# An audio tower on one core: new order strings for five engines, and the convolution's product terms stacked on 128 rows

## The chip, the core and the metric

The kernel runs on one core of a Trainium2 chip. The metric is the time of one launch in microseconds of device time; a smaller number is better. Each comparison is made on the same chip.

## What is computed

The input x has 64 sequences of 256 positions with 80 channels. Each step below adds to h, and `norm` is a layer normalization over the 128 features of a position.

```python
h = conv(x)                      # 5 taps, 80 -> 128, bias, relu, batch normalization over all 64*252 positions
h = h + softmax_attention(norm(h))        # 8 heads of 16, a band of width 5 gets 0.1 added to its scores
h = h + top2_experts(norm(h))             # 8 experts, 128 -> 256 -> 128, gelu, softmax gate, best two
h = h + linear_attention(norm(h))         # 8 heads, elu+1 features of 16, values of 64, causal running sums
h = h + causal_and_experts(norm(h))       # causal softmax attention with 2 heads of 64, then 8 experts
                                          # 128 -> 512 -> 128, gelu by tanh, all eight weighted by a softmax gate
```

All in float32. The convolution is

```python
g = x[:, vi[:, None] + ctx[None, :], :].reshape(64, 252, 5 * 80)
y = relu(einsum('blk,ok->blo', g, W) + b)
```

## The kernel before

**Numbers in two parts.** TensorE multiplies float16 here. A float32 number is cast to float16 (`hi`), and what is left of it is cast too (`lo`). A product is three matmuls, hi·hi, lo·hi and hi·lo, by the helper `mm3` (L1358 to L1360), so most matmuls in the profile have one of these three lines.

**Units of work.** Two sequences make a pair: 2 x 252 positions, 504 columns. There are 32 pairs, called p. A layer of experts works in chunks of 128 hidden features: 16 chunks for the first layer (kind 0) and 32 for the second (kind 1), so 48 chunks a pair. The upward product of a chunk (`hidden`) is three matmuls of 504 columns into PSUM bank `pf`, then a gelu on ScalarE (L935), a cast to `hid_hi` on VectorE (L1328) and a subtraction to `hid_lo` on GpSimd (L724). The downward product (`output`) is twelve matmuls of 128 columns a chunk; when an expert is complete, VectorE adds it to h with its gate (L1342, four instructions, semaphore `gated`), and PE may not write the next expert's sum before that.

**The convolution** is a stage of its own ahead of everything. For each pair SyncE loads the input, PE transposes it (`turn_input`, L1372, four transposes of 128 positions x 80 channels), ScalarE casts to `xf_hi` (L747), VectorE subtracts to `xf_lo` (L962), and PE does `taps`: five taps of three matmuls. All of them take 128 rows, of which 80 hold channels and 48 hold zeros. ScalarE applies the relu (L754), VectorE takes the statistics (L968), and SyncE stores the result in DRAM (`y_scratch`). Between these, the weights of all other layers arrive in eight pieces and are split by ScalarE (L740) and VectorE (L952). GpSimd builds constants (L623, L607). Order on PE: turn of pair p+1, taps of pair p. VectorE starts by splitting the tap weights (`low_of_piece(0)`), and PE waits for that.

**The rounds.** The rest is one unrolled program by `run_rounds`: a start, 30 equal middle rounds, and an end. A round r works on different pairs at once: `q`, queries and keys of the softmax attention of pair r+2; `a`, the softmax attention, first gate and its preparation of pair r+1; `l`, linear attention, causal attention and second gate of pair r; `h` and `o`, upward and downward products of the chunks of both expert layers. Each engine has its own program, and what stands after what on each engine is written down in a string: one letter is one step of that stream on that engine. `PE_ROUND` has 186 letters, `DVE_ROUND` 144, `ACT_ROUND` 116, `POOL_ROUND` 80, `SP_ROUND` 10; the strings `*_START` and `*_END` do the same for the start and the end. Engines wait for each other by semaphores. In `PE_START` the letter `w` is a filler, a matmul whose result nobody reads (L1787).

A few lines say what the strings do:

```python
def in_order(order, parts):
    for part in order:
        if part in parts:
            next(parts[part])
```

Names that the prediction uses: `row_max` and `causal_add` (L1285, L1290) are the mask and the maxima of the causal scores; L1305 scales probabilities; L1196 and L1199 make the feature map elu+1 of queries and then of keys in `fs1`, and PE transposes the mapped keys (L1573); `minus_max` (L1133) is the maximum of a head's softmax scores; L1122 adds the value bias of the softmax attention; L1435 transposes a normalized pair of the convolution's result, 128 x 126 float32.

## Time and profile before

| | us |
|---|---|
| median of 3 runs | 3990.13 |
| lowest and highest run | 3986.05, 3990.76 |
| the profiled execution | 3990.81 |
| its span | 3989.1 |
| PE busy | 3827.6 (96%) |
| PE weight loads | 2742.8 (69%) |
| DVE (VectorE) busy | 3155.2 (79%) |
| ACT (ScalarE) busy | 2855.2 (72%) |
| POOL (GpSimd) busy | 2782.1 (70%) |

The profile is of one execution. Busy time is the time in which an engine executed at least one instruction; waits on semaphores aren't busy. PE is TensorE's matmuls, whose records overlap, since one is some 0.2 us under way when the next starts; so a pause of PE between two groups is read from their starts. "<-" in a row of waits names whom the engine waited for last. Lines such as L1342 are lines of the kernel before; the changed kernel has other line numbers for the same code.

### The profile page before, as it was taken

What the parts mean: (1) busy time and instruction counts of PE and PEld (TensorE: products, weight loads), DVE (VectorE), ACT (ScalarE), POOL (GpSimd) and SP (SyncE); (2) the same over time, 40 slices, a digit from 0 to 9 for tenths busy, and PEclk for the clock granted to TensorE, in tenths of its full rate; (3) what the DMA queues carried; (4) which work ended last, traced back from release to release, by engine and by line L of the source; (5) the groups of instructions that cost most, each with busy time, mean ns of one, the idle gap of its engine ahead of it and who ended that gap; (6) DMA issues with size and microseconds to landing.
All of it is one profiled execution on the core that took longest, in us unless ns stands there. A gap on an engine that the chain in (4) does not pass through costs nothing.

```text
span 3989.1 us, 105187 instructions
## 1 busy us (share of the span) xinstructions
PE 3827.6 (96%) x41541; PEld 2742.8 (69%) x41541; DVE 3155.2 (79%) x8623; ACT 2855.2 (72%) x4958; POOL 2782.1 (70%) x2725
## 2 busy tenths in 40 slices
PE   9899999999999999999999999999999999999988
PEld 4356767777667777776777777677777767777766
DVE  4367888887888778888878788878878887888876
ACT  4257777777777777777777777777777777777764
POOL 2156777777767777776777777777777677777766
PEclk9999999999999999999999999999999999999999
DMA  6111110011111001111000111100111110011100
GB/s 181 55 30 30 33 33 17 22 30 30 33 33 32 18 20 33 30 33 33 26 24 20 30 33 33 33 17 23 29 30 33 33 33 18 20 33 30 30 17 7
DMA packets 137277, 127.71 MB, mean 32 GB/s; under 512 B 29008, under 2 KB 135568, under 8 KB 136784
## 3 DMA queue, kind: packets, MB, share of 16 engines
q1 hardware_dynamic: 136784, 120.97, 10.5%
q8 instruction: 329, 5.39, 0.6%
q14 instruction: 164, 1.34, 0.1%
HBM read 71.12 MB, written 49.55 MB: 30 GB/s over the span
## 4 chain that ended last, share of the span: by engine, by line
PE 71%; DVE 16%; ACT 6%; POOL 3%; issue 2%; DMA 1%; SPq 1%; ACTq 0%; DVEq 0%
PE pf L1358 12%; PE pf L1360 11%; PE pf L1359 11%; PE pa L1653 5%; DVE h L1342 4%; PE pa L1358 4%; PE pa L1359 4%; PE pa L1360 4%; PE pa L1503 3%; PE pa L1635 3%; DVE hid_hi L1328 3%; PE pa L1489 2%; ACT hid L935 2%; PE pa L1404 2%; PE pa L1465 2%
## 5 line engine op out<-in xcount | busy, mean ns | idle before, releaser
L724 POOL TENSOR_TENSOR hid_lo<-hid,hid_hi 128x504 f16<-128x504 f32 x1536 | 1805.5, 1192 | 822.5 <-DVE hid_hi L1328 822.5
L935 ACT ACTIVATE hid<-pf,vec 128x504 f32<-128x504 f32 x1536 | 1021.1, 680 | 447.9 <-PE pf L1360 407.2
L1358 PE MATMUL pf<-w_hi,hid_hi 128*126 128x128 f16 x6144 | 1127.4, 224 | 88.0 <-DVE h L1342 79.0
L1360 PE MATMUL pf<-w_hi,hid_lo 128*126 128x128 f16 x6144 | 1108.7, 221 | 0.0
L1359 PE MATMUL pf<-w_lo,hid_hi 128*126 128x128 f16 x6144 | 1108.5, 221 | 0.0
L1358 PEld LDWEIGHTS pf<-w_hi,hid_hi 128*126 128x126 f16 x6144 | 843.4, 137 | 239.5 <-DVE h L1342 161.2
L1359 PEld LDWEIGHTS pf<-w_lo,hid_hi 128*126 128x126 f16 x6144 | 845.1, 138 | 14.0 <-issue 0.2
L1360 PEld LDWEIGHTS pf<-w_hi,hid_lo 128*126 128x126 f16 x6144 | 846.8, 138 | 0.0
L1328 DVE CAST hid_hi<-hid 128x504 f16<-128x504 f32 x1536 | 765.6, 521 | 95.7 <-ACT hid L935 89.4
L1342 DVE SCALAR_TENSOR_TENSOR h<-pf,gates,h 126x128 f32<-126x128 f32 x2048 | 573.5, 342 | 144.7 <-PE pf L1360 141.7
L1358 PE MATMUL pf<-xf_hi,w_hi 128*128 128x504 f16 x1536 | 578.7, 377 | 16.9 <-ACT hid L935 16.1
L1360 PE MATMUL pf<-xf_hi,w_lo 128*128 128x504 f16 x1536 | 577.2, 376 | 0.0
L1359 PE MATMUL pf<-xf_lo,w_hi 128*128 128x504 f16 x1536 | 577.0, 376 | 0.0
L679 POOL TENSOR_TENSOR pt<-pt,band 126x262 f32<-126x262 f32 x512 | 356.8, 715 | 95.5 <-ACT pt L826 95.5
L826 ACT ACTIVATE pt<-pa 126x504 f32<-126x504 f32 x512 | 274.7, 588 | 99.4 <-PE pa L1489 92.4
L1133 DVE TENSOR_REDUCE minus_max<-pa 126x2 f16<-126x504 f32 x512 | 326.1, 676 | 11.7 <-PE pa L1465 10.2
L935 ACT ACT_TABLE_LOAD x218 | 279.7, 1283 | 3.9
L1231 DVE TENSOR_TENSOR fs<-pa,o 128x504 f32<-128x504 f32 x128 | 87.3, 682 | 237.6 <-PE pa L1653 237.4
L1360 PEld LDWEIGHTS pf<-xf_hi,w_lo 128*128 128x128 f16 x1536 | 149.6, 97 | 177.5 <-issue 0.5
L1240 DVE TENSOR_TENSOR pt<-pa,causal 126x504 f32<-126x504 f32 x256 | 173.6, 678 | 67.7 <-PE pa L1635 62.6
L647 POOL TENSOR_TENSOR rstd<-ve,minus_half 126x4 f32<-126x4 f32 x128 | 142.0, 1109 | 119.0 <-DVE ve L1020 119.0
L1358 PEld LDWEIGHTS pf<-xf_hi,w_hi 128*128 128x128 f16 x1536 | 155.2, 101 | 75.7 <-ACT hid L935 34.9
(239 smaller groups left out, 7731.5 us busy)
## 6 DMA issues: line engine op xcount, KB each, us to landing
qk_spread<-terms SPq DMA_DIRECT2D x224, 126.0 KB, 2.6
qk_spread<-terms SPq DMA_DIRECT2D x192, 63.0 KB, 2.3
y_scratch<-hid SPq DMA_DIRECT2D x32, 252.0 KB, 2.1
y_in<-y_scratch SPq DMA_DIRECT2D x32, 252.0 KB, 3.1
terms<-qk_hi SPq DMA_DIRECT2D x32, 252.0 KB, 2.4
terms<-qk_lo SPq DMA_DIRECT2D x32, 252.0 KB, 2.5
qk_spread<-terms SPq DMA_DIRECT2D x32, 252.0 KB
terms<-ot_hi SPq DMA_DIRECT2D x32, 252.0 KB, 2.4
```

The costliest lines, as they stand in the source:

```text
L679: nc.gpsimd.tensor_tensor(strip, strip, band[0:TILE], ALU.mult).then_inc(S0["p_band"], 1)
L724: nc.gpsimd.tensor_tensor(hid_lo[:, c % 8], hid[:, c % HIDS], hid_hi[:, c % 8], ALU.subtract).then_inc(hid_lo_done[c % 2], 1)
L826: nc.scalar.activation(pt[0][0:TILE, i % 8], pa0[0:TILE, i % 2, 0:TOK], ACT.Exp, scale=HEAD ** -0.5).then_inc(S0["p_exp"], 1)
L935: nc.scalar.activation(hid[:, c % HIDS], pf[:, c % 2, 0:TOK], func, bias=vec[:, bias:bias + 1]).then_inc(F["hid_ready"], 1)
L1133: nc.vector.tensor_reduce(minus_max[0:TILE, 2 * b:2 * b + 2, hd // 2, 64 * (hd % 2) + MAX_ROW], pa0[0:TILE, i % 3, 0:TOK].rearrange("p (t ...
L1240: nc.vector.tensor_tensor(pt[1][0:TILE, i % 4].rearrange("p (t q) -> p t q", t=4), pa1[0:TILE, 0, 0:TOK].rearrange("p (t q) -> p t q", t=4 ...
L1328: nc.vector.tensor_copy(hid_hi[:, c % 8], hid[:, c % HIDS]).then_inc(F["hid_hi_done"], 1)
L1342: last = nc.vector.scalar_tensor_tensor(h[0:TILE, i], pf[0:TILE, 2, i * D:(i + 1) * D], gates[0:TILE, kind, i, e:e + 1], h[0:TILE, i], ALU ...
L1358: nc.tensor.matmul(out, ah, bh, start=start, stop=False, skip_group_check=skip)
L1359: nc.tensor.matmul(out, ah, bl, start=False, stop=False, skip_group_check=skip)
L1360: return nc.tensor.matmul(out, al, bh, start=False, stop=stop, skip_group_check=skip)
L1653: last = nc.tensor.matmul(pa1[64 * odd:64 * odd + 64, 1, first:first + TILE], v1[0:TILE, 2 * b + kt, 4 * g + 2 * c + odd], factors[:, cols ...
```

## The change

It has two parts.

First, the convolution. The transposed input is laid on all 128 rows. `x_in` holds each position's 80 channels twice and the first 16 of them once more (`PERIODS` = 176 columns). GpSimd makes the copies (`double`, two instructions a pair). PE transposes two windows of 128 columns of it, one from column 0 into bank `pf` and one from column 48 (`SECOND`) into bank `pa1`. Of the first, rows 0 to 63 become the low halves and the others the high halves (`x_low_high`); of the second, rows 96 to 127 become the low halves (`x_high_low`). The tap weights are loaded in the same arrangement, in five pieces (`load_taps`), their high halves against the first and their low and high halves against the second. So one tap is two matmuls instead of three, with the same three products. The split of the weights' low halves goes from VectorE to GpSimd, in halves of a piece, and GpSimd's constants and the semaphore increments of the start are spread over the convolution. The first pair's input is loaded ahead of the tap weights.

Second, all order strings are new, except `SP_END`. `PE_START` has 178 fillers instead of 197; all other letters are as many as before. The instructions of a round are the same but for ScalarE's table loads, which are put in wherever the function changes: 405 before and 374 after in the whole program.

```diff
-POOL_ROUND = ("llhhhhhhhhllllhhahhaaaaaaaaaalaahhllhaalahahhlhhhhahhlhhlhhhhhhhhhhqhhhhhhhhhhhh")
+POOL_ROUND = ("llhhhhahhhllhllhhhaaaalaaaahhaalaahlahlaaahhlhhhhhhalhhhhhlhhhhhhhhhqhhhhhhhhhhh")
...
+        x_low_high, x_high_low = xf_hi, xf_lo
...
-        x_in = [pt[0][:, i] for i in range(4)]
+        pt0_flat = pt[0][:].rearrange("p c t -> p (c t)")
+        x_in = [pt0_flat[:, i * TILES * PERIODS:(i + 1) * TILES * PERIODS] for i in range(4)]
...
+            def load_taps():
+                taps = w_dram[:, 0:TAPS * D]
+                low_high, high_low = (staging[0][:, i * TAPS * D:(i + 1) * TAPS * D] for i in range(2))
+                for dst, first, last in ((low_high[0:CHANNELS], 0, CHANNELS), (low_high[CHANNELS:128], 0, SECOND),
+                                         (high_low[0:CHANNELS - SECOND], SECOND, CHANNELS),
+                                         (high_low[CHANNELS - SECOND:HIGH_ROWS], 0, LOW_ROWS),
+                                         (high_low[HIGH_ROWS:128], LOW_ROWS, LOW_ROWS + 128 - HIGH_ROWS)):
+                    sp.dma_start(dst, taps[first:last]).then_inc(w_loaded[0], 16)
...
-            load_piece(0)
             sp.wait_ge(started, 1)
             load_x(0, 0)
+            load_taps()
             load_x(0, 1)
             load_piece(1)
...
+            def double(k, u):
+                slot = k % 2 * 2 + u
+                tiles = x_in[slot].rearrange("p (t c) -> p t c", t=TILES)
+                pool.wait_ge(x_loaded[slot], n.plain((k // 2 + 1) * 32))
+                nc.gpsimd.tensor_copy(tiles[:, :, CHANNELS:2 * CHANNELS], tiles[:, :, 0:CHANNELS])
+                nc.gpsimd.tensor_copy(tiles[:, :, 2 * CHANNELS:PERIODS],
+                                      tiles[:, :, 0:PERIODS - 2 * CHANNELS]).then_inc(T["x_doubled"], 1)
+            def low_of_half_piece(i, half):
+                c = half_piece(i, half)
+                if half == 0:
+                    pool.wait_ge(w_hi_done, i + 1)
+                first = half * (PIECE // 2)
+                low = nc.gpsimd.tensor_tensor(w_lo[:, c], staging[i % 2][:, first:first + PIECE // 2], w_hi[:, c],
+                                              ALU.subtract)
+                if half == 1:
+                    low.then_inc(w_lo_done, 1)
...
+            double(0, 0)
+            double(0, 1)
+            double(1, 0)
+            double(1, 1)
+            for k in range(PAIRS // 2 - 1):
+                i = piece_split_at(k - 1) if k else None
+                if i is not None:
+                    low_of_half_piece(i, 0)
+                if k + 2 < PAIRS // 2:
+                    double(k + 2, 0)
+                if i is not None:
+                    low_of_half_piece(i, 1)
+                if k + 2 < PAIRS // 2:
+                    double(k + 2, 1)
+                constants(k)
+                for s in from_start[k::PAIRS // 2 - 1]:
+                    pool.sem_inc(s, START)
...
             def high_of_piece(i):
-                act.wait_ge(w_loaded[i % 2], 16 * (i // 2 + 1))
+                act.wait_ge(w_loaded[i % 2], 16 * (i // 2 + 1) + (1 - i % 2) * 16 * (TAP_LOADS - 1))
                 c = piece(i)
-                nc.scalar.copy(w_hi[:, c], staging[i % 2][:, 0:c.stop - c.start]).then_inc(w_hi_done, 1)
+                if i == 0:
+                    nc.scalar.copy(w_lo[:, 0:TAPS * D], staging[0][:, TAPS * D:2 * TAPS * D]).then_inc(w_hi_done, 1)
+                else:
+                    nc.scalar.copy(w_hi[:, c], staging[i % 2][:, 0:c.stop - c.start]).then_inc(w_hi_done, 1)
             def high_of_input(k, u):
                 p = k * 2 + u
-                act.wait_ge(T["x_turned"], n(p + 1))
+                act.wait_ge(T["x_turned"], n(2 * p + 1))
                 act.wait_ge(T["y_pre"], n(p - 1))
-                nc.scalar.copy(xf_hi[0:CHANNELS, u], pf[0:CHANNELS, u]).then_inc(T["x_hi_done"], 1)
+                nc.scalar.copy(x_low_high[:, u], pf[:, u]).then_inc(T["x_hi_done"], 1)
+                act.wait_ge(T["x_turned"], n(2 * p + 2))
+                nc.scalar.copy(x_high_low[:, u], pa1[:, u]).then_inc(T["x_hi_done"], 1)
...
+            def taps_of_weights():
+                taps = staging[0][:, TAPS * D:2 * TAPS * D]
+                dve.wait_ge(w_loaded[0], 16 * TAP_LOADS)
+                nc.vector.tensor_copy(w_hi[:, 0:TAPS * D], staging[0][:, 0:TAPS * D])
+                dve.wait_ge(w_hi_done, 1)
+                nc.vector.tensor_tensor(w_lo[0:HIGH_ROWS, 0:TAPS * D], taps[0:HIGH_ROWS], w_lo[0:HIGH_ROWS, 0:TAPS * D],
+                                        ALU.subtract).then_inc(bn_step, 1)
+                dve.wait_ge(bn_step, 1)
+                again = LOW_ROWS - SECOND
+                nc.vector.tensor_copy(w_lo[0:again, 0:TAPS * D], taps[0:again]).then_inc(w_lo_done, 1)
+            taps_of_weights()
             dve.wait_ge(started, 1)
             dve.wait_ge(ident_built, 1)
             def low_of_input(k, u):
                 p = k * 2 + u
-                dve.wait_ge(T["x_hi_done"], n(p + 1))
-                nc.vector.tensor_tensor(xf_lo[0:CHANNELS, u], pf[0:CHANNELS, u], xf_hi[0:CHANNELS, u],
-                                        ALU.subtract).then_inc(T["x_lo_done"], 1)
+                dve.wait_ge(T["x_hi_done"], n(2 * p + 1))
+                nc.vector.tensor_tensor(x_low_high[0:LOW_ROWS, u], pf[0:LOW_ROWS, u], x_low_high[0:LOW_ROWS, u],
+                                        ALU.subtract)
+                dve.wait_ge(T["x_hi_done"], n(2 * p + 2))
+                nc.vector.tensor_tensor(x_high_low[HIGH_ROWS:128, u], pa1[HIGH_ROWS:128, u],
+                                        x_high_low[HIGH_ROWS:128, u], ALU.subtract).then_inc(T["x_lo_done"], 1)
...
-                if piece_split_at(k) is not None:
-                    low_of_piece(piece_split_at(k))
...
             def turn_input(k, u):
                 p = k * 2 + u
                 slot = k % 2 * 2 + u
-                pe.wait_ge(x_loaded[slot], n.plain((k // 2 + 1) * 32))
+                pe.wait_ge(T["x_doubled"], n(p + 1))
                 pe.wait_ge(T["x_lo_done"], n(p - 1))
-                for i in range(4):
-                    last = nc.tensor.transpose(pf[0:CHANNELS, u, i * 128:(i + 1) * 128],
-                                               x_in[slot][:, i * CHANNELS:(i + 1) * CHANNELS], ident[:])
-                last.then_inc(T["x_turned"], 1)
+                for bank, first in ((pf, 0), (pa1, SECOND)):
+                    for i in range(TILES):
+                        at = i * PERIODS + first
+                        last = nc.tensor.transpose(bank[:, u, i * 128:(i + 1) * 128], x_in[slot][:, at:at + 128],
+                                                   ident[:])
+                    last.then_inc(T["x_turned"], 1)
             def taps(k, u):
                 p = k * 2 + u
                 pe.wait_ge(T["x_lo_done"], n(p + 1))
                 pe.wait_ge(T["y_ready"], n(p - 1))
+                out = pa0[:, u, 0:TOK].rearrange("p (b l) -> p b l", b=2)
                 for c in range(TAPS):
-                    xs = [v[:, u, :].rearrange("p (b l) -> p b l", b=2)[:, :, c:c + SEQ]
-                          for v in (xf_hi, xf_lo)]
-                    last = mm3(pa0[:, u, 0:TOK].rearrange("p (b l) -> p b l", b=2), W("tok", c * D, D),
-                               xs, c == 0, c == TAPS - 1)
+                    for x, w in ((x_low_high, w_hi), (x_high_low, w_lo)):
+                        last = nc.tensor.matmul(out, w[:, c * D:(c + 1) * D],
+                                                x[:, u, :].rearrange("p (b l) -> p b l", b=2)[:, :, c:c + SEQ],
+                                                start=c == 0 and w is w_hi, stop=c == TAPS - 1 and w is w_lo)
```

In the convolution, PE's program for one pair (transposes and the first taps) reads before

```order
L1372 MATMUL pf<-ident,pt 80x128 x8
L1358 MATMUL pa<-xf_hi,w_hi 128x504
L1359 MATMUL pa<-xf_lo,w_hi 128x504
L1360 MATMUL pa<-xf_hi,w_lo 128x504
L1358 MATMUL pa<-xf_hi,w_hi 128x504
L1359 MATMUL pa<-xf_lo,w_hi 128x504
L1360 MATMUL pa<-xf_hi,w_lo 128x504
```

and after the change, from the second turn on,

```order
L1461 MATMUL pf<-ident,pt 128x128 x4
L1461 MATMUL pa<-ident,pt 128x128 x4
L1472 MATMUL pa<-xf_hi,w_hi 128x504
L1472 MATMUL pa<-xf_lo,w_lo 128x504
L1472 MATMUL pa<-xf_hi,w_hi 128x504
L1472 MATMUL pa<-xf_lo,w_lo 128x504
```

The transposes have doubled and now take 128 columns each; a tap is two matmuls, one with `w_hi` and one with `w_lo`.

Place A is on VectorE, in a middle round where the causal scores of a pair and the first experts of another meet. Before, from one gated addition of an expert (L1342) over mask and maxima to the next:

```order
L1342 SCALAR_TENSOR_TENSOR h<-pf,gates,h 126x128 x4
L1328 CAST hid_hi<-hid 128x504 x2
L1285 TENSOR_TENSOR o<-pa,causal_add 126x378
L1290 TENSOR_REDUCE row_max<-o 126x1 x2
L1328 CAST hid_hi<-hid 128x504
L1342 SCALAR_TENSOR_TENSOR h<-pf,gates,h 126x128 x4
L1285 TENSOR_TENSOR o<-pa,causal_add 126x378
```

After (L1429 is the gated addition, L1372 and L1377 mask and maxima, L1384 a reciprocal of the sums):

```order
L1429 SCALAR_TENSOR_TENSOR h<-pf,gates,h 126x128 x4
L1372 TENSOR_TENSOR o<-pa,causal_add 126x378
L1377 TENSOR_REDUCE row_max<-o 126x1 x2
L1372 TENSOR_TENSOR o<-pa,causal_add 126x378
L1377 TENSOR_REDUCE row_max<-o 126x1 x2
L1429 SCALAR_TENSOR_TENSOR h<-pf,gates,h 126x128 x4
L1384 RECIPROCAL inv_sum<-row_sum 126x4
```

The casts of hidden chunks between the two gated additions have moved behind them, and the mask and maxima of the fourth score block stand ahead of the second addition.

Place B is on VectorE too, further on in the same round, from the low half of the linear attention's input (`xt_lo`) to the second feature map (the second pair of L1196 and L1199). Before:

```order
L1025 TENSOR_TENSOR xt_lo<-pa,xt_hi 128x504
L1328 CAST hid_hi<-hid 128x504
L1133 TENSOR_REDUCE minus_max<-pa 126x2 x2
L1328 CAST hid_hi<-hid 128x504
L1196 TENSOR_SCALAR o<-fs 128x504
L1199 SCALAR_TENSOR_TENSOR fs<-pa,o 128x504
L1203 CAST ot_hi<-fs 128x504
L1206 TENSOR_TENSOR ot_lo<-fs,ot_hi 128x504
L1196 TENSOR_SCALAR o<-fs 128x504
L1199 SCALAR_TENSOR_TENSOR fs<-pa,o 128x504
L1203 CAST ot_hi<-fs 128x504
```

After (L1220 is the maximum, L1283 and L1286 the feature map, L1429 the gated addition):

```order
L1112 TENSOR_TENSOR xt_lo<-pa,xt_hi 128x504
L1220 TENSOR_REDUCE minus_max<-pa 126x2
L1429 SCALAR_TENSOR_TENSOR h<-pf,gates,h 126x128 x4
L1220 TENSOR_REDUCE minus_max<-pa 126x2
L1283 TENSOR_SCALAR o<-fs 128x504
L1286 SCALAR_TENSOR_TENSOR fs<-pa,o 128x504
L1220 TENSOR_REDUCE minus_max<-pa 126x2
L1290 CAST ot_hi<-fs 128x504
L1293 TENSOR_TENSOR ot_lo<-fs,ot_hi 128x504
L1283 TENSOR_SCALAR o<-fs 128x504
L1286 SCALAR_TENSOR_TENSOR fs<-pa,o 128x504
L1290 CAST ot_hi<-fs 128x504
```

Two casts have left this stretch, and a gated addition and one more maximum have come into it; they stand ahead of the second map.

## Rows read from the trace of the kernel before

**Rows 1.** Windows: length, busy PE, PEld, DVE, ACT, POOL (x count), clock, DMA share, GB/s.

```profile
12.00:125.00 113.00, 113.00 (x591) 59.00 (x589) 55.31 (x70) 48.58 (x70) 21.24 (x26) 1.00 0.55 166
125.00:350.00 225.00, 196.27 (x1641) 113.24 (x1640) 135.66 (x385) 108.17 (x198) 98.26 (x106) 0.95 0.10 29
350.07:3749.60 3399.53, 3295.07 (x36917) 2409.63 (x36915) 2792.24 (x7744) 2550.77 (x4437) 2495.98 (x2436) 1.00 0.10 28
3749.60:3989.00 239.40, 217.68 (x2382) 158.17 (x2379) 170.39 (x424) 144.95 (x252) 163.98 (x149) 0.99 0.06 16
```

**Rows 2.** Who waited for whom on PE: us in total, times, longest us.

```profile
PE pf L1358 <- DVE h L1342: 79.0, 66, 2.1
```

**Rows 3.** Timeline of SP's queue: the output stores of two rounds, 10 apart in number.

```profile
1005.12 0.83 SPq L500 DMA_DIRECT2D out<-h  x2
...
1122.34 0.83 SPq L500 DMA_DIRECT2D out<-h  x2
```

**Rows 4.** Timeline of PE in the convolution: start, us, instruction; the last is 29 pairs on.

```profile
13.18 0.60 PE L1372 MATMUL pf<-ident,pt 128*80 128x128 f32 x4
13.62 0.38 PE L1358 MATMUL pa<-xf_hi,w_hi 128*128 128x504 f16 x1
...
118.57 0.60 PE L1372 MATMUL pf<-ident,pt 128*80 128x128 f32 x4
```

**Rows 5.** Groups by shape, convolution (0 to 125): busy us, mean ns, idle before.

```profile
L754 ACT ACTIVATE hid<-pa,vec 128x504 f32<-128x504 f32 x31 | 21.1, 680 | 62.5 <-PE pa L1360 62.5
...
L962 DVE TENSOR_TENSOR xf_lo<-pf,xf_hi 80x512 f16<-80x512 f32 x32 | 21.5, 671 | 6.4 <-ACT xf_hi L747 6.4
```

**Rows 6.** Groups by shape of POOL, whole span: a copy and a subtraction.

```profile
L691 POOL COPY h<-h 126x512 f32<-126x512 f32 x32 | 19.6, 611 | 1.4 <-DVE h L1342 1.4
...
L724 POOL TENSOR_TENSOR hid_lo<-hid,hid_hi 128x504 f16<-128x504 f32 x1536 | 1805.5, 1192 | 822.5 <-DVE hid_hi L1328 822.5
```

**Rows 7.** Timeline of the first microseconds, all engines and SP's queue.

```profile
0.81 0.42 SPq L453 DMA_DIRECT2D v<-in_weights  x1
...
3.90 0.72 ACT L740 CAST w_hi<-v 128x640 f16<-128x640 f32 x1 [1.82 <-DMA v<-in_weights]
...
5.70 1.90 PE L1372 MATMUL pf<-ident,pt 128*80 128x128 f32 x8 [5.70 <-DVE w_lo L952]
8.38 0.60 PE L1358 MATMUL pa<-xf_hi,w_hi 128*128 128x504 f16 x1 [0.78 <-DVE xf_lo L962]
```

**Rows 8.** Timeline of DVE at place A of one round.

```profile
1007.87 1.12 DVE L1342 SCALAR_TENSOR_TENSOR h<-pf,gates,h 126x128 f32<-126x128 f32 x4
1008.90 0.74 DVE L1328 CAST hid_hi<-hid 128x504 f16<-128x504 f32 x2
1009.56 0.54 DVE L1285 TENSOR_TENSOR o<-pa,causal_add 126x378 f32<-126x378 f32 x1
...
1010.66 1.36 DVE L1328 CAST hid_hi<-hid 128x504 f16<-128x504 f32 x1
1011.95 1.11 DVE L1342 SCALAR_TENSOR_TENSOR h<-pf,gates,h 126x128 f32<-126x128 f32 x4
```

**Rows 9.** Timeline of PE at place A: last matmul ahead of the wait, next, a transpose.

```profile
1010.89 0.38 PE L1360 MATMUL pf<-xf_hi,w_lo 128*128 128x504 f16 x1
1013.11 0.27 PE L1358 MATMUL pf<-w_hi,hid_hi 128*126 128x128 f16 x1 [1.84 <-DVE h L1342]
...
1013.85 0.61 PE L1435 MATMUL pa<-ident,pt 128*126 128x128 f32 x4
```

**Rows 10.** Timeline of DVE at place B of the same round.

```profile
1045.83 0.68 DVE L1025 TENSOR_TENSOR xt_lo<-pa,xt_hi 128x504 f16<-128x504 f32 x1 [0.29 <-ACT xt_hi L778]
...
1046.76 1.27 DVE L1133 TENSOR_REDUCE minus_max<-pa 126x2 f16<-126x504 f32 x2
...
1051.81 0.42 DVE L1203 CAST ot_hi<-fs 128x504 f16<-128x504 f32 x1
```

**Rows 11.** Groups by line of ACT: a table load.

```profile
L792 ACT ACT_TABLE_LOAD x62 | 79.5, 1283 | 1.1
```

140 lines of the change are left out of this document (78 added, 62 removed).

## The prediction

> **What bounds the kernel now.** I read the busy times by stretch first, then who waits for whom on PE, then the timelines of the two spots where the change has something to say. PE is busy for all of the convolution, for 3295.07 of the 3399.53 us of 29 rounds, and for 196.27 of 225.00 us and 217.68 of 239.40 us of the stretches ahead of and behind them, and its granted clock is 1.00 in the first two named and 0.95 at worst [rows 1]. No other engine passes 83% anywhere. So what counts is PE's own work, and the idle time that is left between: 104.5 us in the rounds, 28.7 us in the start, 21.7 us in the end. The longest wait on PE is for the gated additions on DVE (L1342), 79.0 us in 66 waits [rows 2]. One round lasts 1122.34 - 1005.12 = 117.22 us [rows 3], so 0.01 us in one round is 0.3 us in the whole.
>
> The sum is made against the profiled execution, 3990.81 us (span 3989.1 and 1.7 around it). It is 0.7 us above the median of the three timed runs, so both stand for the same time. About 0.2%, 8 us, can be told from no change.
>
> **The convolution.** A pair of sequences takes (118.57 - 13.18) / 29 = 3.634 us on PE, with nothing between [rows 4]. Of that four transposes take 13.62 - 13.18 = 0.44, so 15 matmuls take 3.19, or 0.213 each. The change makes it ten matmuls and eight transposes, now of 128 columns of input instead of 80. The trace has a transpose with a full stationary side, L1435: four of them last 0.61 us, against 0.60 for the four of L1372 [rows 4, 9], so I take 0.11 us again. A pair then takes 10 x 0.213 + 8 x 0.11 = 3.01 us, 0.62 less; over 31 steps from pair to pair that is **-19.2 us**.
>
> Does something else become the bound there? ACT gets a second cast of the same width: three instructions of at most 0.68 us per pair [rows 5], 2.0 of 3.01 us, and every fourth pair a piece of the weights. DVE has two subtractions of 0.67 [rows 5] and the statistics, about 2.0, and loses the low halves of the weights. These go to POOL, idle so far: two copies per pair, of 320 and 64 numbers a partition, against 0.61 us for 512 [rows 6], so about 0.4 + 0.2, and two subtractions of 913 numbers per four pairs, each 1.19 x 913/504 = 2.16 [rows 6]. That is 6.7 us per four pairs, with the constants and the semaphores of the start about 9 to 10 of PE's 12.0. It fits on average; the input is loaded about three pairs ahead, so an uneven pair is covered too. The chain transposes, cast, cast, subtraction, subtraction is 0.44 + 4 x 0.7 = 3.2 us with its last part behind other work, and one more turn and one more set of taps, 3.9 us, lie over it. If that cover is gone the gain shrinks by what is late. I keep zero extra, and bound it by no gain at all (3.634 stays).
>
> The beginning costs. Before, the tap weights are the first load (0.81), landed and cast at 3.90, and PE starts at 5.70, its matmuls at 8.38 [rows 7]. Now two input loads stand ahead on SP's queue and the taps are five loads: seven issues of 0.42 us from about 1.3, the last landing 3.1 later, at 7.3; a cast, the subtraction and one more copy lead to PE at about 9.3, and the longer chain to the taps at about 13.1. PE works at the slow level for its first microseconds in both (its first eight transposes take 1.90 us where warm they take 0.88 [rows 4, 7]), so it is warm sooner relative to the taps, and the first set ends at about 16.1 instead of 13.18: **+2.9 us**. Bounds: 0 (the later loads overlap as the single one does) and +6. Together the convolution is -16.
>
> At this spot a rule speaks against the change. The clock was granted in full through 113 us in which 12% of PE's time was transposes; the change makes that 29% [rows 1, 4]. The Trainium skill, TensorE: Matmul & The Clock Gate, section "Part 4: PE-mode transpose", says that transposes don't count as activity of the array as matmuls do and don't bring it to full clock. By that the convolution could fall to the lower level and the sum would be the slow rival's below. I keep the full clock, because ten matmuls in a row stand between the transposes.
>
> **The rounds.** Same instructions in another order, so only idle time can go or come. Two places differ most.
>
> *Place A*, causal scores beside the first experts. PE stands still from the end of the matmul of 1010.89 to 1013.11, 2.0 us, because its next group waits for a gated addition (1011.95) on DVE [rows 8, 9]. DVE took 4.08 us from one gated addition (1007.87) to the next: the addition itself 1.03, two casts 0.66, mask and maxima 1.10, and then one cast that lasted 1.36 instead of 0.33 [rows 8]. The new order has addition, mask and maxima twice, addition: 1.03 + 2.20 = 3.23. PE has one hidden chunk (three matmuls, 0.64) more to do meanwhile. The stop shrinks by 0.85 + 0.64 to 0.5; a shorter one behind it is covered by more work, but ACT's exponentials, now ahead of one more chunk, may give back some. I take -1.5 us, bounds 0 and -2.5.
>
> The cast's 1.36 us lie over two POOL subtractions. The Trainium skill, SBUF — State Buffer, section "Who interferes with whom", states that DVE in its fast two-port mode and GpSimd take one pair of ports as an exclusive lock for a whole instruction; that fits this row, and by it the new order is safe here, as no cast stands between the two additions. Without the lock the gain would be the same by the counts less about 1 us.
>
> *Place B*, softmax maxima beside the linear attention's feature map. PE's transposes of the keys wait for the second map, which ends as DVE goes on at 1051.81, and PE arrives just then: no slack and no stop. From the subtraction of 1045.83 DVE needed 5.98 us [rows 10]. The new order puts one gated addition (1.03) and one more maximum (0.59, from 1046.76) in and two casts (0.66) out: +0.96. PE's own work between gains 0.25. That is +0.7 us of new stop. Ahead of it the layer statistics now stand behind four additions of the value bias, with less than that more work on PE: +0.3, but I give it back for the hidden casts that no longer stand in the way. So +0.7, bounds 0 and +1.5.
>
> Also one of 13 table loads per round goes, 1.28 us of ACT [rows 11], since the last hidden chunk of the second kind now stands ahead of the gate's exponential. PE is not held by ACT there, so it counts as nothing; were ACT late, it would be worth up to 1.28. The rounds: (-1.5 + 0.7) x 30 = **-24 us**. Bounds: everything idle gone, -104 [rows 1], and both places at their bad ends, +1.5 x 30 = +45.
>
> **Start and end.** PE_START has 19 filler matmuls less (L1787), 19 x 0.213 = 4.0 us of time that the order expects not to wait. I take **-3 us**, bounds -28 (all idle) and +5; the end 0, bounds -10 and +5.
>
> Sum: 3990.8 - 19.2 + 2.9 - 24 - 3 = **3948 us**.
>
> **The rivals.**
> 1. *The stop only moves.* Place A's gain and B's loss cancel over 30 rounds. For it: PE, DVE and ACT all run dense there, and both orders are nearly full. 3990.8 - 16 - 3 = **3972**.
> 2. *The rounds close up.* Most small stops go, 2.7 us a round: 3990.8 - 16 - 81 - 3 = **3891**. For it: idle time is 3.6 us a round by the busy times; against: place B.
> 3. *The convolution doesn't get its due*: POOL's doubling or the longer chain sets 3.6 us per pair again. 3990.8 + 3 - 24 - 3 = **3967**. Against it the loads by engine above.
> 4. *Slower: place B decides.* If the second map comes 2 us late and A gives 0.8, each round is 1.2 longer: 3990.8 - 16 - 3 + 36 = **4008**. It decides from 0.9 us a round on (27 us against the 19 gained and the 8 that can be told). For it: no slack there now; against: work can be moved over a stop of that size, and DVE has 16% free.
> 5. *Slower: the clock.* At the lower level a matmul takes twice 0.213, 0.43, and a transpose 1.90 / 8 = 0.24, a pair 6.2 us: 2.5 x 32 = +80 instead of -19, **4045**.
>
> **How the numbers follow.** Forecast 48%, own range 3915 to 3965; rival 1 25%; rival 2 10%; rival 3 8%; rival 4 7%; rival 5 2%. The range 3897 to 3985 leaves out rivals 4 and 5 and the far half of rival 2. Faster by more than 8 us: the forecast, rivals 2 and 3 and nearly all of rival 1, 0.88. Within: 0.05. Slower: 0.07.
>
> **What would show it.** Right: transposes of the convolution 3.01 us apart per pair and the last taps at 109 to 110 instead of 125.6; first taps near 13; output stores 116.4 apart; at place A PE waits 0.5 us and not 1.84 for L1429; at place B about 0.7 us for L1286; 374 table loads. Wrong: a pair above 3.3 us, PE waiting for the POOL copies, a granted clock under 1.00 between 15 and 110, stores 117.2 apart or more, or waits of over 1 us at places that had none.

## The result, and the profile after

The change takes 3970.39 us (median of 5 runs, 3965.92 to 3973.69) against 3990.13 us before on the same chip. The ratio is 0.9952, 95% interval 0.9937 to 0.9966: faster by 20 us where 42 were forecast. The profiled execution took 3969.31 us, its span is 3967.6.

The stretches of the change: from 12 us to the last taps, from there to 350, 29 rounds, the end (columns as in [rows 1]).

```profile
12.00:108.00 96.00, 95.21 (x565) 58.63 (x564) 65.05 (x95) 63.42 (x102) 68.22 (x105) 1.00 0.65 198
108.00:350.00 242.00, 211.94 (x1891) 126.54 (x1890) 159.51 (x423) 122.06 (x223) 115.34 (x125) 0.97 0.12 35
393.39:3794.83 3401.44, 3310.55 (x36919) 2415.67 (x36918) 2795.74 (x7743) 2521.86 (x4408) 2503.64 (x2436) 1.00 0.10 28
3794.83:3967.60 172.77, 154.72 (x1591) 111.54 (x1589) 120.20 (x295) 95.01 (x169) 111.65 (x94) 0.96 0.05 13
```

PE in the convolution: the first turn, the first taps, and two turns one pair apart.

```profile
9.66 1.09 PE L1461 MATMUL pf<-ident,pt 128*128 128x128 f32 x4 [9.66 <-POOL pt L643]
...
13.10 0.39 PE L1472 MATMUL pa<-xf_hi,w_hi 128*128 128x504 f16 x1
...
100.30 0.60 PE L1461 MATMUL pf<-ident,pt 128*128 128x128 f32 x4
...
103.31 0.60 PE L1461 MATMUL pf<-ident,pt 128*128 128x128 f32 x4
```

The last taps end at 108.5 instead of 125.6. The first output store of the rounds stands at 393.39 instead of 419.01; 29 rounds take 3401.44 us instead of 3399.96, and the end 172.8 instead of 170.1. So the span's 21.5 us are 17.0 of convolution, 8.6 of start, -1.5 of rounds and -2.6 of end. The rounds were to give 24 and gave nothing. In them PE's idle time fell by 13.6 us, from 104.5 to 90.9, and its busy time rose by 15.1, with the same matmuls: short pauses lie inside the overlapping records and count as busy (of the stop of 1.58 us below, 1.16 count as idle; of the 2.01 before, 1.84). So the idle time that the forecast bounds the rounds by could fall without the rounds getting shorter. The stores of the change, one round apart, and the queue in between:

```profile
979.80 0.83 SPq L523 DMA_DIRECT2D out<-h  x2
...
1010.13 0.39 SPq L527 DMA_DIRECT2D terms<-qk_hi  x1
...
1012.65 3.34 SPq L537 DMA_DIRECT2D qk_spread<-terms  x5
...
1096.90 0.83 SPq L523 DMA_DIRECT2D out<-h  x2
```

Who waited for whom on PE (us in total, times, longest): the gated additions lost 21 of their 79.0 us [rows 2], in more waits; the second is new in the rounds, where such waits came to 0.9 us before.

```profile
PE pf L1445 <- DVE h L1429: 57.8, 94, 1.2
PE pa L1555 <- DMA qk_spread<-terms: 31.6, 30, 2.7
```

Before, two more stood among the first:

```profile
PE pf L1358 <- ACT hid L935: 16.1, 33, 0.6
PE pf L1358 <- POOL hid_lo L724: 8.7, 29, 0.5
```

In the 29 rounds alone, the additions go from 70.0 to 53.3 us, these two from 14.3 and 8.2 to nothing, the DMA from 0.9 to 26.5. So the new order did close other stops, and opened new ones.

**Place A** on VectorE, one round. The two gated additions of the forecast are those of 985.80 and 989.03.

```profile
977.51 1.23 DVE L1363 TENSOR_TENSOR v<-v,inv_norm 126x1024 f32<-126x1024 f32 x1
978.65 1.12 DVE L1429 SCALAR_TENSOR_TENSOR h<-pf,gates,h 126x128 f32<-126x128 f32 x4
979.69 0.42 DVE L1415 CAST hid_hi<-hid 128x504 f16<-128x504 f32 x1
980.01 0.74 DVE L1366 TENSOR_SCALAR pt<-pa,qk_gain 128x504 f32<-128x504 f32 x1
980.67 0.68 DVE L1181 TENSOR_TENSOR h<-pa,ha 126x512 f32<-126x512 f32 x1
981.26 0.74 DVE L1415 CAST hid_hi<-hid 128x504 f16<-128x504 f32 x2
...
983.13 1.25 DVE L1415 CAST hid_hi<-hid 128x504 f16<-128x504 f32 x1
...
985.80 1.11 DVE L1429 SCALAR_TENSOR_TENSOR h<-pf,gates,h 126x128 f32<-126x128 f32 x4
...
989.03 1.12 DVE L1429 SCALAR_TENSOR_TENSOR h<-pf,gates,h 126x128 f32<-126x128 f32 x4
```

PE there:

```profile
984.49 0.48 PE L1782 MATMUL pa<-pt 64*126 64x126 f32 x2
...
986.97 0.27 PE L1445 MATMUL pf<-w_hi,hid_hi 128*126 128x128 f16 x1 [1.16 <-DVE h L1429]
```

and before, the same score matmuls and the output chunk behind them:

```profile
1008.14 0.49 PE L1692 MATMUL pa<-pt 64*126 64x126 f32 x4
1008.46 0.60 PE L1694 MATMUL pa<-pt 64*126 64x252 f32 x4
1009.04 0.27 PE L1358 MATMUL pf<-w_hi,hid_hi 128*126 128x128 f16 x1
```

GpSimd in the change:

```profile
977.50 2.24 POOL L799 TENSOR_TENSOR hid_lo<-hid,hid_hi 128x504 f16<-128x504 f32 x1
980.18 1.14 POOL L799 TENSOR_TENSOR hid_lo<-hid,hid_hi 128x504 f16<-128x504 f32 x1 [0.44 <-DVE hid_hi L1415]
981.76 2.35 POOL L799 TENSOR_TENSOR hid_lo<-hid,hid_hi 128x504 f16<-128x504 f32 x2 [0.43 <-DVE hid_hi L1415]
984.46 1.14 POOL L799 TENSOR_TENSOR hid_lo<-hid,hid_hi 128x504 f16<-128x504 f32 x1 [0.36 <-DVE hid_hi L1415]
```

From 985.80 to 989.03 are the 3.23 us of the forecast, and the stop at 989 is 0.53 us, as forecast. But a stop that I had not looked for stands one addition earlier. From the start of the score matmuls (984.49) to the output chunk behind them (986.97) are 2.48 us, where before it was 0.90 (1008.14 to 1009.04): a stop of 1.58 us, ended by the addition of 985.80. 1.58 + 0.53 = 2.11 us, for 2.01 before [rows 9]. VectorE has no idle time of over 0.1 us from 977.5 to that addition; its other casts run for the most part while GpSimd pauses, and the one that met a subtraction (983.13, GpSimd busy with two from 981.76 to 984.11) lasts 1.25 us instead of 0.41.

**Place B** on VectorE, the subtraction and the cast behind the second map, and PE's transposes of the keys, which wait for that map:

```profile
1021.60 0.68 DVE L1112 TENSOR_TENSOR xt_lo<-pa,xt_hi 128x504 f16<-128x504 f32 x1
...
1028.29 0.42 DVE L1290 CAST ot_hi<-fs 128x504 f16<-128x504 f32 x1
```

```profile
1028.31 0.66 PE L1663 MATMUL pa<-ident,fs 128*126 128x128 f32 x4
```

**Place C**, which I had not costed. The strings put the projections of the softmax queries and keys four output chunks later, and the first scores of the next round only one output chunk and two hidden chunks later. Behind the projections stand two evictions, a store to DRAM (1010.13), its landing 2.5 us on, and five loads. From the store's issue to the first scores are 8.6 us. Before it was 9.8, and nothing waited:

```profile
1030.17 0.39 SPq L504 DMA_DIRECT2D terms<-qk_hi  x1
...
1040.00 0.43 PE L1465 MATMUL pa<-qk_spread 64*126 64x252 f16 x4
```

Now PE waits:

```profile
1017.55 0.38 PE L1447 MATMUL pf<-xf_hi,w_lo 128*128 128x504 f16 x1
1018.72 0.43 PE L1555 MATMUL pa<-qk_spread 64*126 64x252 f16 x4 [0.80 <-DMA qk_spread<-terms]
```

Since this wait ends with a DMA, rounds are no longer equal: 116.80 to 117.70 us and one of 120.60, where before all but one were within 0.05 us of each other. In the round of 120.60 (from 2502.7 on) the wait for the DMA is 2.72 us. Less than 2 us after it PE runs at the lower clock level for a while: the mean granted clock is 0.65 from 2544 to 2548 and 0.93 from 2548 to 2552, and matmuls of 504 columns start 0.42 us apart instead of 0.21. So of that round's 3.4 us over a usual one, 1.9 are the longer stop, and I put the rest down to the clock.

### The profile page after: what moved, and what is told of

Its sections match the earlier page's. It is cut to its first block, busy times and chain, and to the rows that moved or that the text cites. A ratio compares the mean times of both kernels' runs of the same rounds, so it can differ in the third digit from the quotient of the medians.

```text
span 3967.6 us, 105198 instructions
## 1 busy us (share of the span) xinstructions
PE 3817.6 (96%) x41490; PEld 2747.6 (69%) x41490; DVE 3175.9 (80%) x8649; ACT 2838.6 (72%) x4959; POOL 2840.8 (72%) x2806
## 4 chain that ended last, share of the span: by engine, by line
PE 53%; DVE 30%; ACT 5%; POOL 4%; DMA 4%; issue 3%; SPq 2%; ACTq 0%; DVEq 0%; POOLq 0%
PE pf L1445 9%; PE pf L1447 8%; PE pf L1446 8%; DVE minus_max L1220 5%; DVE hid_hi L1415 5%; PE pa L1743 5%; DVE h L1429 4%; PE pa L1593 3%; PE pa L1725 3%; DMA qk_spread<-terms 3%; PE pa L1579 2%; PE pa L1445 2%; POOL hid_lo L799 2%; ACT hid L1015 2%; SPq L537 2%
## 5 line engine op out<-in xcount | busy, mean ns | idle before, releaser
L1429 DVE SCALAR_TENSOR_TENSOR h<-pf,gates,h 126x128 f32<-126x128 f32 x2048 | 573.0, 341 | 106.2 <-PE pf L1447 103.9
L1220 DVE TENSOR_REDUCE minus_max<-pa 126x2 f16<-126x504 f32 x512 | 333.3, 682 | 76.9 <-PE pa L1555 73.4
L722 POOL TENSOR_TENSOR rstd<-ve,minus_half 126x4 f32<-126x4 f32 x128 | 153.8, 1201 | 75.0 <-DVE ve L1107 75.0
```

The lines of the kernel that those rows point to most:

```text
L1220: nc.vector.tensor_reduce(minus_max[0:TILE, 2 * b:2 * b + 2, hd // 2, 64 * (hd % 2) + MAX_ROW], pa0[0:TILE, i % 3, 0:TOK].rearrange("p (t ...
L1429: last = nc.vector.scalar_tensor_tensor(h[0:TILE, i], pf[0:TILE, 2, i * D:(i + 1) * D], gates[0:TILE, kind, i, e:e + 1], h[0:TILE, i], ALU ...
```

## The experiments

In the edits, A0 to A15 are the chunks of the first expert layer and B0 to B31 those of the second; the letter ahead of the colon is the one in the string. Each kernel was timed against the kernel before on the same chip; times are medians, ratios are to before, and what is said against the change is the difference of two medians, as a rule from different chips, on which the kernel before took 3987.6 to 3991.5 us. Rounds are the mean of the 29 between the output stores of its profile.

**Which part of the change gives what.** Three kernels exchange order strings and nothing else:

```diff
 conv_alone:     the changed kernel, all strings of before
 strings_alone:  the kernel before, all strings of the change
 rounds_old:     the changed kernel, the five *_ROUND strings of before
```

> The changed convolution with all order strings of before. Theory (parts add up): the convolution gives its 17 us whatever the strings are, the rounds keep their 117.24 us, so 3973 (ratio 0.9957), last taps at 108.5, output stores 117.24 apart. Rival (the new convolution also brought the 8.6 us found between the taps' end and the first output store, because GpSimd's constants are now built beside it and the attention part starts less crowded): 3964 to 3965. Rival (strings and convolution only pay together): over 3980.

> The kernel before with all order strings of the change. Theory: start -8.6, rounds +1.5, end +2.6 as read from the two traces, so about 3985.5 (ratio 0.9989), last taps still at 125.6, the wait of the first scores for the spread queries in every round. Rival (the start's gain belongs to the convolution): 3994, ratio 1.001.

> The changed kernel with only the five repeated order strings (those of the 29 equal rounds) taken from before. Theory: the rounds go back to 117.24 us each, 3400.0 for 29, which is only 1.5 us less than the change's, so 3968 to 3970, no difference that can be measured from the change. The stop at the 8th to 10th chunk comes back to 2.0 us (place A), the first scores' wait for the spread queries goes (place C): gain and loss of the new strings cancel. Rival (the first and last pairs' strings fit only the new repeated ones): 5 to 10 us slower than the change.

conv_alone: 3973.92 us, ratio 0.996 (0.9947 to 0.9972), first store at 401.7, rounds 117.25. strings_alone: 3991.68 us, 1.0004 (0.9995 to 1.0013), first store at 411.9, rounds 117.37 with three of 118.6 to 120.1. rounds_old: 3970.41, 0.9951 (0.9937 to 0.9965), first store at 394.4, rounds 117.30. Read from the first store, the convolution gives 17.3 us with the old strings and 17.5 to 18.5 with the new ones of the start, the start strings give 7.1 us with the old convolution and 7.3 to 8.3 with the new one. The repeated strings give nothing: without them the change is as fast. The rival that strings and convolution only pay together is out. strings_alone missed its expectation by 6 us, though its first store is 7.1 us earlier: in its profile the rounds take 3.8 us more than before and the end 0.3, and the profiled execution (3987.8) is 3.9 us below the median of its eleven.

**Place C, three ways.** q_early moves the projections back, s0_later the first scores, fewer_loads leaves two of the five loads out.

```diff
 q_early
-PE:  ... l:lgt h:B0 o:A12 o:A13 q:q q:k ...      DVE: ... o:A6 l:sm h:B0 q:qlo q:klo ...
+PE:  ... l:lgt q:q q:k h:B0 o:A12 o:A13 ...      DVE: ... q:qlo q:klo o:A6 l:sm h:B0 ...
-ACT: ... h:A15 l:gexp h:B0 q:qhi q:khi ...
+ACT: ... h:A15 q:qhi q:khi l:gexp h:B0 ...
 s0_later
-PE:  ... a:s0 o:B2 a:s1 ...
+PE:  ... o:B2 a:s0 a:s1 ...
 fewer_loads
-SPREAD0, SPREAD1 = 6 * 16, 9 * 16
+SPREAD0, SPREAD1 = 4 * 16, 9 * 16
...
-                load_term(0, 1, 1, K_LO)
-                load_term(0, 2, 0, Q_LO)
```

> The changed kernel, in the repeated strings the queries' and keys' projections moved ahead of one first-product chunk and two output chunks on TensorE (3.8 us earlier), and their four evictions one to two places earlier on ScalarE and VectorE. Theory (place C: the chain store, five loads, first scores that the new order moved past costs about 0.97 us a round): the wait of the first scores for the spread queries goes, rounds of 116.3 to 116.5 us, so 24 to 29 us faster than the change: 3942 to 3946. Rival 1 (the time that the wait takes is only moved: the next stop takes it, as the first scores' time is set by VectorE too): rounds of 117.0 to 117.3, 3962 to 3970. Rival 2 (the evictions, ahead of the gate's exponentials now, delay the gate weights and so the last output chunks): rounds over 117.5, 3978 or more.

> The changed kernel, in the repeated strings of TensorE alone the first score group moved behind one output chunk (1.4 us of other work ahead of it). Theory (place C costs what it shows): the wait of the first scores for the spread queries goes, 0.97 us a round, and with it the unequal rounds (116.8 to 120.6), as these come from the landing of the loads; rounds of 116.3 to 116.6, 3941 to 3950. Rival (a stop taken away comes back at the next place): 3962 to 3970.

> A look at the kernel with the first score group one output chunk later, whose time was that of the change. Theory now: the wait for the spread queries is gone, rounds are equal in length, and about 0.9 us of waits for VectorE or ScalarE stand within 10 us behind it. Rival: the wait for the spread queries is still there, since the whole round has moved by as much.

> The changed kernel without the two loads of the low halves of the softmax queries and keys (the last two of five spread loads; the scores then use old low halves, so this work is left out). Theory (place C costs its 0.97 us a round): the wait of the first scores goes, rounds of equal length near 116.3, 3940 to 3945. Rival, after the run in which the score group stood later and nothing was gained (the scores' wait covers a wait of the next chunk, which appears in its place): rounds of 117.0 to 117.3, equal in length, 3964 to 3971.

q_early: 4001.41 us, 1.0027 (1.0017 to 1.0038), 31 us slower than the change; rival 2 gave the time, but named another wait. The DMA wait is gone and the rounds are equal but for one, but at 118.4 us:

```profile
PE pf L1445 <- DVE h L1429: 58.0, 94, 1.2
PE pf L1445 <- ACT hid L1015: 49.2, 31, 1.7
```

ScalarE waits 1.67 us for the projections it is to evict, and the gate's exponential with its two table loads and the hidden chunk B0 stand behind them; PE waits 1.8 us for that chunk.

s0_later: 3969.12 us, 0.9953 (0.9939 to 0.9966), no gain. s0_later_look is the same kernel, one execution of 3978.57 us with rounds of 117.52, so its trace may not stand for the others. In it the DMA wait is down to 16.0 us, not gone as its expectation had it, and a new one is there, score groups waiting 24.8 us in 36 waits for VectorE's maxima: the wait moved.

fewer_loads: 3954.78 us, 0.9912 (0.9898 to 0.9925). Rounds are 116.86 us but for one of 117.60, their mean is 116.89. So place C costs 117.29 - 116.89 = 0.40 us a round, 12 us in all (16 by the medians of the launches), not the 0.97 of its stop: part of that comes back as a wait for the normalized input (19.4 us in 30 waits, L864 of that kernel). Both my expectations missed; the truth lies between them.

c_swap tried to have these 0.4 us (0.43 in its expectation) with a smaller move, one output chunk.

```diff
-PE: ... o:A12 o:A13 q:q q:k ...   ACT: ... h:B0 q:qhi q:khi ...   DVE: ... h:B0 q:qlo q:klo ...
+PE: ... o:A12 q:q q:k o:A13 ...   ACT: ... q:qhi q:khi h:B0 ...   DVE: ... q:qlo q:klo h:B0 ...
```

> The changed kernel with the queries' and keys' projections one output chunk earlier on TensorE and their evictions ahead of one hidden chunk on ScalarE and VectorE, so that the store of the high halves, which sets the five loads behind it, goes 0.6 us earlier. Theory (place C is worth 0.43 us a round, as the run without two loads showed): 0.3 to 0.45 us a round, 9 to 14 us faster than the change, 3956 to 3961, rounds nearly equal in length. Rival (the hidden chunk B0, 1.2 us later on ScalarE, is waited for by TensorE as in the run with the projections 3.8 us earlier): rounds 117.3 or more, 3970 to 3990.

4018.4 us, 1.0074 (1.0061 to 1.0087): equal rounds of 118.96, PE waits 43.0 us in 31 waits for ScalarE's hidden chunk. That is the rival's wait, but the time is 28 us beyond its range; a second wait, 31.2 us in 34 for the normalized input (L866), is part of it.

**Place A by VectorE's order.** a_before puts the forecast's saving between two additions into the old strings, a_early moves the additions of the new ones.

```diff
 a_before (DVE, strings of before)
-... o:A0 h:A4 h:A5 l:s2_2 h:A6 o:A1 ...
+... o:A0 l:s2_2 h:A4 o:A1 h:A5 h:A6 ...
 a_early (DVE)
-... h:A4 l:s2_1 h:A5 o:A0 l:s2_2 l:s2_3 o:A1 ...
+... h:A4 o:A0 l:s2_1 h:A5 l:s2_2 o:A1 l:s2_3 ...
```

Here `h` is a cast of a hidden chunk, `o` a gated addition, `l:s2_` a mask with its maxima.

> The changed kernel with the repeated strings of before, and in VectorE's one of these the second gated addition of place A ahead of two casts and behind one: the forecast's own reason by itself, 1.3 us less between the two additions. Forecast's theory: the stop of 2.0 us shrinks to 0.5 to 0.8, 36 to 45 us in all, 3925 to 3935. Theory now (the stop only moves): the next stops of before, 0.75 and 0.37 us, take part of it, because the casts put back hold the low halves on GpSimd and the next output chunk: 0.3 to 0.8 us a round, 3946 to 3961.

> The changed kernel, in VectorE's repeated string the two gated additions of place A each one group of mask and maxima (1.1 us) and a cast earlier. Theory (the load decides, the order moves it): the first stop shrinks from 1.58 to 0.2, the second grows from 0.53 to 0.9 to 1.2, as what was put behind the first addition stands ahead of the second: 0.4 to 1.0 us a round, 3940 to 3958, and the exponentials behind start later. Rival (they are the bound then: ScalarE's exponentials 1.1 us later are waited for by the turns of the probabilities): no gain or a loss, 3966 to 3985.

a_before: 3970.91 us, 0.9958 (0.9944 to 0.9971), rounds of 117.3, no gain against rounds_old. Both theories expected one (3925 to 3935, 3946 to 3961). The waits for additions fall from 76.6 us (rounds_old) to 40.5, and those for GpSimd's low halves grow from 9.1 to 38.0:

```profile
PE pf L1445 <- DVE h L1429: 40.5, 37, 1.2
PE pf L1445 <- POOL hid_lo L799: 38.0, 92, 0.7
```

a_early: 4034.2 us, 1.0118 (1.0104 to 1.0131), 64 us slower than the change and beyond both of its ranges. The waits for additions are down to 12.0 us, and PE waits 53.3 us in 32 waits for ScalarE's hidden chunks and 17.4 for the masks. The stop at the additions went, and a larger one came up elsewhere.

**Place A by load.** dve_less leaves out most of a VectorE instruction ahead of it, q2_act and q2_act_old move another to ScalarE, under the new and the old repeated strings.

```diff
 dve_less
+                heads, inv = heads[:, 0:1, 0:1], inv[:, 0:1, 0:1]
                 nc.vector.tensor_tensor(heads, heads, inv, ALU.mult).then_inc(S1["qkn_ready"], 1)
 q2_act, q2_act_old
-                nc.vector.tensor_scalar(q2t, pa1[:, 0, 0:TOK], qk_gain[:, 0:1], None, ALU.mult
-                                        ).then_inc(S1["q2_ready"], 1)
+                nc.scalar.activation(q2t, pa1[:, 0, 0:TOK], ACT.Identity,
+                                     scale=qk_gain[:, 0:1]).then_inc(S1["q2_ready"], 1)
```

> The changed kernel with the scaling of the causal queries and keys by their norms (1.23 us of VectorE ahead of place A) done for one head of one tile only, so this work is left out. Theory (place A is a stretch in which VectorE is full from the gate weights to the second mask, and the order inside it only moves TensorE's stop): the stops there (1.58 and 0.53 us) shrink by about 1.1 us together, so 30 to 33 us faster than the change, 3937 to 3942. Rival (the stop hangs on the addition's place among its neighbours, or on the slow cast beside GpSimd, not on VectorE's load): under 0.3 us a round, 3961 to 3970.

> The changed kernel with the scaling of the causal queries (0.74 us of VectorE, in the full stretch ahead of place A) done by ScalarE instead, beside its copy of the keys. Theory (with the new strings VectorE's load sets TensorE's stops at place A, ScalarE has idle time there): place A's two stops of 2.1 us shrink by 0.5 to 0.7 us, rounds of 116.5 to 116.8, 15 to 21 us faster than the change, 3949 to 3955. Rival (ScalarE's 0.6 us more delay the keys' copy and the hidden chunks behind it): 3966 to 3985.

> The same move of the query scaling to ScalarE, with the repeated strings of before. Theory (with the old strings VectorE still waits 0.38 us for TensorE behind this scaling, ahead of place A, and is full only from the first gated addition on): no gain, rounds of 117.1 to 117.3, 3967 to 3972. Rival (VectorE's load matters as much with either order): 15 to 21 us faster, 3949 to 3955.

dve_less: 3948.3 us, 0.9904 (0.9889 to 0.9919), 19 to 22 us faster than the change (by ratio and by time), so VectorE's load does count, but for less than the 30 to 33 us expected. Its rounds are 0.71 us shorter. PE's first stop at place A falls from 1.58 to 1.06 us (982.66 to 984.62, less 0.90), the second stays at 0.53, and VectorE now stands idle there for 0.30 and 0.55 us, waiting for PE, so it is no longer full. q2_act: 3967.55, 0.9949 (0.9937 to 0.9962), 3 us, not to be told from nothing where 15 to 21 were expected. q2_act_old: 3972.0, 0.9954 (0.994 to 0.9967), nothing, as expected. Why 0.74 us off the full engine gave nothing, VectorE's rows of q2_act tell:

```profile
979.73 1.12 DVE L1429 SCALAR_TENSOR_TENSOR h<-pf,gates,h 126x128 f32<-126x128 f32 x4
980.76 0.41 DVE L1415 CAST hid_hi<-hid 128x504 f16<-128x504 f32 x1
981.09 0.68 DVE L1184 TENSOR_TENSOR h<-pa,ha 126x512 f32<-126x512 f32 x1
981.69 1.31 DVE L1415 CAST hid_hi<-hid 128x504 f16<-128x504 f32 x2
...
984.21 1.18 DVE L1415 CAST hid_hi<-hid 128x504 f16<-128x504 f32 x1
...
986.81 1.11 DVE L1429 SCALAR_TENSOR_TENSOR h<-pf,gates,h 126x128 f32<-126x128 f32 x4
```

The two casts come 0.6 us earlier, meet GpSimd's subtraction of 981.25, and last 1.31 instead of 0.74. From addition to addition are 7.08 us, for 7.15 without the move. The casts took the time back. In dve_less, where GpSimd's first subtraction lasted 1.23 instead of 2.24 us because the product beside it was gone, no cast there lasts over 0.74. So dve_less also took 1.0 us off GpSimd, and its gain is not VectorE's alone.

**Place A by GpSimd.** sub_less shortens five subtractions, sub_q2 has the query scaling on ScalarE besides. pool_less was meant to do the same, but its condition never held, so all its subtractions kept 504 columns. It is the changed kernel once more (3971.11 us, 0.9955, 0.9943 to 0.9968) and tests nothing.

```diff
 sub_less
+                w = slice(0, 32 if p >= 2 and kind == 0 and 2 <= c <= 6 else TOK)
-                nc.gpsimd.tensor_tensor(hid_lo[:, c % 8], hid[:, c % HIDS], hid_hi[:, c % 8],
+                nc.gpsimd.tensor_tensor(hid_lo[:, c % 8, w], hid[:, c % HIDS, w], hid_hi[:, c % 8, w],
```

> The changed kernel with GpSimd's subtraction for the hidden chunks A2 to A6 of the middle rounds on 32 of 504 columns (the low halves of the others are old, so this work is left out). Theory (place A is set by the alternation of VectorE's casts and GpSimd's subtractions, which don't run beside each other: a cast of 0.41 us lasts 1.25 when a subtraction is running): with about 1.0 us less in each of five subtractions no cast lasts over 0.8 us there, and the stops of 1.6 and 0.5 us shrink by 1.0 to 1.8: 29 to 52 us faster than the change, 3918 to 3941. Rival (VectorE's own work sets the stops, GpSimd is beside it): under 0.3 us a round, 3961 to 3970.

> The changed kernel with GpSimd's subtractions of the hidden chunks A2 to A6 on 32 of 504 columns in the rounds from the third pair on (the low halves of the others are old, so this work is left out). Theory (VectorE is full at place A, and its waits for GpSimd's subtractions are part of that load: the cast of 1.25 us there lasts 0.41 alone): the cast falls to 0.4 to 0.7 us and TensorE's two stops shrink by 0.5 to 1.0 us, 14 to 29 us faster than the change, 3942 to 3957. Rival (the stops hang on something that neither engine's time enters): under 0.2 us a round, 3965 to 3973.

> The same shorter subtractions with the query scaling on ScalarE. Theory: with few subtractions left for the casts to wait for, VectorE's 0.74 us counts, where alone it was taken back by slower casts: another 0.3 to 0.7 us a round, 9 to 20 us faster than the shorter subtractions alone. Rival (TensorE or ScalarE bounds by then): within 4 us of it.

sub_less: 3933.65 us, 0.9862 (0.9846 to 0.9877), 37 us faster than the change, more than the 14 to 29 expected. Its VectorE and PE at place A:

```profile
974.24 1.12 DVE L1430 SCALAR_TENSOR_TENSOR h<-pf,gates,h 126x128 f32<-126x128 f32 x4
...
978.71 0.41 DVE L1416 CAST hid_hi<-hid 128x504 f16<-128x504 f32 x1
...
980.47 1.12 DVE L1430 SCALAR_TENSOR_TENSOR h<-pf,gates,h 126x128 f32<-126x128 f32 x4
```

```profile
980.07 0.49 PE L1783 MATMUL pa<-pt 64*126 64x126 f32 x4
...
981.65 0.27 PE L1446 MATMUL pf<-w_hi,hid_hi 128*126 128x128 f16 x1 [0.65 <-DVE h L1430]
```

The cast falls from 1.25 to 0.41 us, the way from addition to addition from 7.15 to 6.23, and PE's first stop from 1.58 to 0.68 (from 980.07 to 981.65, less 0.90); the second stays at 0.53. The cast's 0.84 us are nearly all of VectorE's 0.92, so at this place the gain is the cast's wait for the subtractions. That 0.9 us is most of a round's gain, 117.29 to 116.15; of the other 0.2 us, 0.1 is the change's round of 120.60, which has no like here (the longest is 116.81), and the rest I did not trace to a place. sub_q2: 3936.13, 0.9868 (0.985 to 0.9885), no more, where 9 to 20 us were expected: the pair of casts still meets the full subtraction of chunk A1 and again lasts 1.31 us.

rn_early and rn_q2 (the same with the query scaling on ScalarE) move GpSimd's power for the norms, 3.14 us, ahead of two subtractions.

```diff
-POOL: ... h:B29 h:B30 h:B31 l:rn ...
+POOL: ... h:B29 l:rn h:B30 h:B31 ...
```

> The changed kernel with GpSimd's power for the norms of the causal queries and keys (3.14 us) ahead of two hidden subtractions in the repeated string; it then starts when the sums are there, in GpSimd's idle 0.98 us, and the scaling on VectorE and the subtractions of place A are free about 0.9 us earlier. Theory (GpSimd's queue sets place A): 0.4 to 0.9 us a round, 12 to 26 us faster than the change, 3944 to 3958. Rival 1 (no effect, VectorE's order holds the scaling back anyway): 3966 to 3971. Rival 2 (the two subtractions 2 us later hold ScalarE's hidden chunks, which share four buffers, or the output chunks): slower by 0.3 to 1 us a round, 3979 to 4000.

> The same earlier power together with the query scaling on ScalarE. Theory: VectorE's 0.74 us, which alone gave 2 us in all because a cast filled it by waiting for a subtraction, now counts for a part: 3 to 15 us faster than the earlier power alone. Rival (the casts take it back again): within 4 us of it.

4006.91 us, 1.0048 (1.0035 to 1.006), and 4007.78, 1.0044 (1.003 to 1.0058): 37 us slower than the change, and the two are equal, as rn_q2's rival said. Of rn_early's texts rival 2 had the sign, not the size nor the wait. The two subtractions now lie beside the gate's products on VectorE, and PE waits 29.3 us in 30 waits for the gate terms.

```profile
981.64 1.37 DVE L1164 TENSOR_TENSOR ob<-lg 126x256 f32<-126x256 f32 x1
983.04 1.25 DVE L1169 TENSOR_TENSOR ob<-ob,earlier 126x256 f32<-126x256 f32 x1
```

These products last 0.43 us each in the change, where only the power runs beside them.

No version was found that computes all of it and is faster than the change by more than can be told.

## Why the prediction was wrong

- **Convolution, -16: right.** A pair takes 3.01 us as worked out, the first turn stands at 9.66 (forecast 9.3), the first taps at 13.10 (13.1), the last end at 108.5 (109 to 110), and the clock stays at 1.00 with 29% transposes. 17.0 us in the traces, 17.3 between the stores of conv_alone and before. Rivals 3 and 5 are out. The doubt drawn from the Trainium skill (TensorE: Matmul & The Clock Gate, "Part 4: PE-mode transpose") did not come true here: with ten matmuls between eight transposes the granted clock was 1.00 from 12 to 108 us.
- **Start, -3: mis-sized.** It gave 8.6, and 7.1 with the start strings alone. From the last taps to the first store PE's idle time did not fall, it rose from 29.5 to 30.6 us; its busy time fell by 9.7. The fillers are 4.0 of that. The mean granted clock rose from 0.96 to 0.98 there (rounds_old 0.98, conv_alone with the old start strings 0.96), which over some 290 us is about 6 us less work time by my estimate: a term that the forecast didn't have. Why the clock stays up longer isn't shown.
- **Rounds, -24: this step failed.** They made the kernel 1.5 us slower. Of its two terms, place A (-1.5 us a round) is the wrong one: the stop I looked at shrank from 2.01 to 0.53 us as worked out, but 1.58 us came up one addition earlier, so A gave +0.1. The sign that I had named for place A, a wait of 0.5 us, came true and was no evidence of a gain. I had counted VectorE between two additions and not from the addition ahead of them. Of the three casts that left that interval, two (A4, A5) stand in front of it now, not behind as the section on the change says, and the first of them waits for a subtraction, which costs 0.84 us. In a_before, with the casts put behind the additions instead, the saving between two additions gave nothing either; there the waits for low halves took it. Place B (+0.7) was too high: from the subtraction to the end of the second map are 6.69 us (1021.60 to 1028.29) instead of 5.98 (6.94 forecast), but PE waits only 0.14; so rival 4 is out. Place C (+0.40) was left out: I priced the instructions that moved on PE, VectorE and ScalarE and not the chain store, five loads, scores that the projections issue. The round is 0.05 us longer in all, so the other stops gave 0.59 back; among them are those for hidden chunks and low halves, which are gone (22.5 us in 29 rounds). The forecast had no term for them.
- **End, 0: right in size** (+2.6 in one trace; in the profile of rounds_old, whose end strings are the new ones too, the end takes 169.1 us, 1.0 less than before).
- **Rival 1, "the stop only moves", 3972, comes nearest.** Its heading is what happened at place A, and it had 25%; the evidence for it stood in the forecast: PE, DVE and ACT all run dense there. Its account is another, that B's loss cancels A's gain, and B lost 0.14 us. That its time fits within 2 us is in part luck: the start gave 5.6 us more than it says, the rounds and the end 4.1 less. My range holds the measured time only because it was drawn wide enough to take in this rival; the account behind 3948 is wrong.
- **The rule on the shared ports.** Casts that met a subtraction early took 1.18 to 1.36 us in the rows shown, and sub_less shows the price at place A: about 0.9 of 1.14 us a round. I drew the wrong conclusion from the Trainium skill, SBUF — State Buffer, section "Who interferes with whom": the new order was safe between the two additions, and unsafe ahead of them. An order that moves casts moves the place where they meet the subtractions.

What stays open: why sub_less leaves 0.68 us of the first stop, where 0.1 us a round of its gain come from, and why the start's clock is higher. To take the subtractions off GpSimd in earnest (onto ScalarE, say) was not tried.
